# A delta recurrence with the sequence index innermost, sums by three additions, and its 16 blocks written out

### Which function is being tuned?

```python
def out_step(M, xs):
    qt, kt, vt = xs
    yt = jnp.einsum('bhnde,bhne->bhnd', M, qt)
    Mk = jnp.einsum('bhnde,bhne->bhnd', M, kt)
    kouter = kt[..., None, :]
    M = M - alpha * (Mk[..., None] * kouter) + beta * (vt[..., None] * kouter)
    return (M, yt)
```

### What was edited?

The tiles of the recurrence get the sequence index as the last axis in place of `e`. The sum over `e` on VectorE, one reduction, becomes three additions in place that halve the rows (4, 2, 1 of 8 slices). The copies of ScalarE and the operand of `sum_y` follow the new layout. The loops over blocks on TensorE, ScalarE and VectorE become Python loops, so that all 16 blocks are written out with constant semaphore values.

```diff
-            kwq = sbt("kwq", [P, 2, 3, SUB, NS, B, DH])
-            mkq = sbt("mkq", [P, 2, (NS + 1) * SUB, B, DH])
+            kwq = sbt("kwq", [P, 2, 3, SUB, NS, DH, B])
+            mkq = sbt("mkq", [P, 2, (NS + 1) * SUB, DH, B])
...
-            state = sbt("state", [P, 2, B, DH])
+            state = sbt("state", [P, 2, DH, B])
...
-                with engine.Fori(0, (NBLK - 2) // 2) as i:
+                for i in range((NBLK - 2) // 2):
                     for k in range(2):
                         phase(i, k)
...
-                        rows = mkq[:, par, 0:NS * SUB].rearrange("p (n t) b e -> p e t n b", n=NS)
+                        rows = mkq[:, par, 0:NS * SUB].rearrange("p (n t) e b -> p e t n b", n=NS)
...
-                    phase(0, 0)
-                    phase(0, 1)
-                    with pe.Fori(1, (NBLK - 2) // 2) as i:
-                        for k in range(2):
-                            phase(i, k)
+                    loop(pe, phase)
...
-                            to = kwq[:, k, PLACE[m // 4]].rearrange("p t n b e -> p (t n b) e")
+                            to = kwq[:, k, PLACE[m // 4]].rearrange("p t n e b -> p e (t n) b")
                             e = 2 * (m % 4)
-                            act.activation(to[:, :, e:e + 2].rearrange("p n e -> p e n"),
-                                           bank[RING[m % EARLY]][:, :].rearrange("p (e n) -> p e n", e=2),
+                            act.activation(to[:, e:e + 2],
+                                           bank[RING[m % EARLY]][:, :].rearrange("p (e m b) -> p e m b", e=2, b=B),
                                            ACT.Identity).then_inc(spread_in, 1)
...
-                                    elif op == 1:
-                                        ins = dve.tensor_reduce(dot[:, part],
-                                                                mkq[:, par, (k + 1) * SUB:(k + 2) * SUB, bs, :], AX.X,
-                                                                ALU.add)
+                                    elif op < 3:
+                                        w = rows[:, :, 0:DH >> op]
+                                        ins = dve.tensor_tensor(w, w, rows[:, :, DH >> op:2 * DH >> op], ALU.add)
+                                    elif op == 3:
+                                        ins = dve.tensor_tensor(dot[:, part], rows[:, :, 0], rows[:, :, 1], ALU.add)
...
-                    steps(0, 0, 0)
-                    steps(1, 0, 1)
-                    with dve.Fori(1, NBLK // 2 - 1) as i:
-                        v.enter(i - 1, 2 * PER)
-                        for k in range(2):
-                            steps(i * 2 + k, i, k)
-                        v.leave(NBLK // 2 - 2)
-                    steps(NBLK - 2, NC - 1, 0)
-                    steps(NBLK - 1, NC - 1, 1)
+                    for n in range(NBLK):
+                        steps(n, n // 2, n % 2)
```

More of the change, by code:

```diff
@@ L1407, in build @@
             XQ, XW, XK = range(3)
-            kwq = sbt("kwq", [P, 2, 3, SUB, NS, B, DH])
-            mkq = sbt("mkq", [P, 2, (NS + 1) * SUB, B, DH])
+            kwq = sbt("kwq", [P, 2, 3, SUB, NS, DH, B])
+            mkq = sbt("mkq", [P, 2, (NS + 1) * SUB, DH, B])
             ub = sbt("ub", [P, 2, SUB, NS, B])
-            state = sbt("state", [P, 2, B, DH])
+            state = sbt("state", [P, 2, DH, B])
             dot = sbt("dot", [P, 2, SUB, HB])
-            outer = sbt("outer", [P, 2, SUB, HB, DH])
-            pair = sbt("pair", [P, 2, 2, HB, DH])
-            near = sbt("near", [P, 2, HB, DH])
+            outer = sbt("outer", [P, 2, SUB, DH, HB])
+            pair = sbt("pair", [P, 2, 2, DH, HB])
+            near = sbt("near", [P, 2, DH, HB])
             corr = sbt("corr", [P, 2, NP, HC])
@@ L1527, in _ @@
                     v.step(dve.memset(state[:, 0, :, :], 0.0))
-                    PER = NS * 7 * 2 - 1
                     def corrections(c, par, k):
@@ L1547, in steps @@
                         for k in range(NS):
-                            for op in range(7 if not (last and k == NS - 1) else 3):
+                            for op in range(9 if not (last and k == NS - 1) else 5):
                                 for part in range(2):
                                     bs = slice(part * HB, (part + 1) * HB)
-                                    now = state[:, k % 2, bs, :]
+                                    now = state[:, k % 2, :, bs]
                                     u = ub[:, par, :, k, bs]
-                                    nxt = state[:, (k + 1) % 2, bs, :]
+                                    rows = mkq[:, par, (k + 1) * SUB:(k + 2) * SUB, :, bs]
+                                    nxt = state[:, (k + 1) % 2, :, bs]
                                     if ready[part] is not None:
@@ L1559, in steps @@
                                         ins = dve.tensor_tensor(
-                                            mkq[:, par, k * SUB:(k + 2) * SUB, bs, :],
-                                            now.unsqueeze(1).broadcast_to((P, 2 * SUB, HB, DH)),
-                                            kwq[:, par, XQ:XW + 1, :, k, bs, :].rearrange("p x t b e -> p (x t) b e"),
+                                            mkq[:, par, k * SUB:(k + 2) * SUB, :, bs],
+                                            now.unsqueeze(1).broadcast_to((P, 2 * SUB, DH, HB)),
+                                            kwq[:, par, XQ:XW + 1, :, k, :, bs].rearrange("p x t e b -> p (x t) e b"),
                                             ALU.mult)
-                                    elif op == 1:
-                                        ins = dve.tensor_reduce(dot[:, part],
-                                                                mkq[:, par, (k + 1) * SUB:(k + 2) * SUB, bs, :], AX.X,
-                                                                ALU.add)
-                                    elif op == 2:
+                                    elif op < 3:
[3 more added lines that the diff above has]
+                                        ins = dve.tensor_tensor(dot[:, part], rows[:, :, 0], rows[:, :, 1], ALU.add)
+                                    elif op == 4:
                                         ins = dve.tensor_tensor(u, dot[:, part], u0[:, :, k, bs], ALU.add)
-                                    elif op == 3:
+                                    elif op == 5:
                                         if k == 0 and part == 0:
@@ L1573, in steps @@
                                         ins = dve.tensor_tensor(
-                                            outer[:, part], kwq[:, par, XK, :, k, bs, :],
-                                            u.unsqueeze(3).broadcast_to((P, SUB, HB, DH)), ALU.mult)
-                                    elif op == 4:
+                                            outer[:, part], kwq[:, par, XK, :, k, :, bs],
+                                            u.unsqueeze(2).broadcast_to((P, SUB, DH, HB)), ALU.mult)
+                                    elif op == 6:
                                         ins = dve.tensor_tensor(pair[:, part], outer[:, part, 0:2], outer[:, part, 2:4],
                                                                 ALU.add)
-                                    elif op == 5:
+                                    elif op == 7:
                                         ins = dve.tensor_tensor(near[:, part], now, pair[:, part, 0], ALU.add)
@@ L1582, in steps @@
                                         ins = dve.tensor_tensor(nxt, near[:, part], pair[:, part, 1], ALU.add)
-                                    if k == NS - 1 and op == 6 and part == 1:
+                                    if k == NS - 1 and op == 8 and part == 1:
                                         ins.then_inc(blk_done, 1)
@@ L1587, in steps @@
                                         ready[part] = v.value()
-                                if k == NS - 1 and op == 2:
+                                if k == NS - 1 and op == 4:
                                     dve.wait_ge(chain, v.value())
                                     corrections(c, par, par)
-                    steps(0, 0, 0)
-                    steps(1, 0, 1)
-                    with dve.Fori(1, NBLK // 2 - 1) as i:
-                        v.enter(i - 1, 2 * PER)
-                        for k in range(2):
-                            steps(i * 2 + k, i, k)
-                        v.leave(NBLK // 2 - 2)
-                    steps(NBLK - 2, NC - 1, 0)
-                    steps(NBLK - 1, NC - 1, 1)
+                    for n in range(NBLK):
+                        steps(n, n // 2, n % 2)
                     for k in range(NT // 4):
```

### Where does the old version spend its time?

One profiled execution on the slowest core, in us unless ns is written; L12 is line 12 of the kernel. 1 busy time (PEld: TensorE's weight loads), 2 busy tenths in 40 slices (PEclk: granted clock), 3 DMA queues, 4 the chain that ended last, 5 costly groups with the idle time before them and its releaser, 6 DMA issues. The chain is left out here.

```text
span 1482.7 us, 24037 instructions
## 1 busy us (share of the span) xinstructions
PE 1238.2 (84%) x6939; PEld 874.5 (59%) x6939; DVE 1091.4 (74%) x2812; ACT 881.4 (59%) x1493; POOL 130.1 (9%) x269
## 2 busy tenths in 40 slices
PE   3888888888774899999999979969999999714686
PEld 2455555555463677777787753457777777502465
DVE  6666766767559677777777773869988888696996
ACT  3555555555453789988898874656666666113342
POOL 0111111111013000000000000000000000001662
PEclk9999999999855899999999997989999999955888
DMA  5000000000000111111111100000000000000000
GB/s 185 1 1 1 0 0 0 0 0 0 1 1 0 53 44 43 47 44 42 42 50 42 43 15 0 1 1 1 1 0 0 0 0 0 0 15 1 8 21 28
DMA packets 21999, 27.25 MB, mean 18 GB/s; under 512 B 1680, under 2 KB 11520, under 8 KB 21952
## 3 DMA queue, kind: packets, MB, share of 16 engines
q1 hardware_dynamic: 21952, 26.67, 5.7%
HBM read 24.44 MB, written 2.23 MB: 18 GB/s over the span
## 5 line engine op out<-in xcount | busy, mean ns | idle before, releaser
L1086 DVE TENSOR_TENSOR ffn_hl<-ffnw_w1n,ffn_hh 128x512 fp32r<-128x512 f32 x256 | 171.9, 690 | 96.6 <-ACT ffn_hh L1068 91.3
L606 ACT ACTIVATE att_prob<-bank 128x384 f32<-128x384 f32 x256 | 111.6, 488 | 147.3 <-PE bank L433 147.3
L1062 ACT ACTIVATE ffnw_w1n<-bank,ffn_b1T 128x512 f32<-128x512 f32 x256 | 176.1, 688 | 28.3 <-PE bank L1028 17.1
L1503 ACT ACTIVATE delta_kwq<-bank 128x512 f32<-128x512 f32 x192 | 182.4, 1150 | 14.2 <-PE bank L1446 14.2
L685 DVE TENSOR_REDUCE att_mx<-bank 128x3 f32<-128x384 f32 x256 | 130.1, 551 | 56.6 <-PE bank L419 56.6
L1068 ACT ACTIVATE ffn_hh<-ffnw_w1n 128x512 fp32r<-128x512 f32 x256 | 162.2, 634 | 8.1
L1456 PE MATMUL bank<-delta_mkq,const 128*128 128x256 f32 x256 | 120.8, 640 | 5.5 <-DVE delta_corr L1534 5.5
L1446 PE MATMUL bank<-delta_kq,delta_sel 128*128 (+1 forms) x512 | 116.2, 381 | 0.0
L1026 PE MATMUL bank<-ffn_xh,ffn_w1h 128*128 (+1 forms) x256 | 102.0, 399 | 2.2 <-DVE ffnw_w2n L1127 2.2
L1446 PEld LDWEIGHTS bank<-delta_kq,delta_sel 128*128 128x128 f32 x512 | 96.2, 190 | 12.5
L1027 PE MATMUL bank<-ffn_xh,ffn_w1l 128*128 (+1 forms) x256 | 102.1, 399 | 0.0
(11 more groups left out here) (233 smaller groups left out, 2617.6 us busy)
## 6 DMA issues: line engine op xcount, KB each, us to landing
ffnw_w2n<-gates SPq DMA_DIRECT2D x64, 256.0 KB, 3.1
x<-in_L_attn_x SPq DMA_DIRECT2D x4, 512.0 KB, 6.3
ffnw_w2n<-in_L_ffn_w SPq DMA_DIRECT2D x1, 2048.0 KB
out_x<-x SPq DMA_DIRECT2D x8, 256.0 KB, 2.2
const<-in_const SPq DMA_DIRECT2D x1, 400.0 KB
fp_wdn<-in_L_ffn_w_down SPq DMA_DIRECT2D x1, 176.0 KB, 2.6
gates<-ffn_gT SPq DMA_DIRECT2D x8, 16.0 KB
fp_wgn<-in_L_ffn_w_gate SPq DMA_DIRECT2D x2, 64.0 KB, 1.8
```

Of the source, the lines that this page charges most:

```text
L606: act.activation(prob[:, g % 2, r, :], bank[A_BANK + r][:, 0:3 * P], ACT.Exp).then_inc(p_ready, 1)
L1062: act.activation(hid[:, n % 4, :], bank[n % 4][:, :], ACT.Gelu_apprx_tanh, bias=b1T[:, n:n + 1]).then_inc(hid_ready, 1)
L1086: dve.tensor_tensor(hl[:, n % 4, :], hid[:, n % 4, :], hh[:, n % 4, :].bitcast(F32), ALU.subtract).then_inc(hl_ready, 1)
L1503: act.activation(to[:, :, e:e + 2].rearrange("p n e -> p e n"), bank[RING[m % EARLY]][:, :].rearrange("p (e n) -> p e n", e=2), ACT.Identi ...
```

### How fast was the old version?

| what | value |
|---|---|
| median of three runs | 1484.91 us |
| profiled execution, own time / span | 1484.52 us / 1482.7 us |
| busy share of the span: TensorE / VectorE / ScalarE / GpSimd | 84% / 74% / 59% / 9% |
| granted TensorE clock, 1000 to 1260 us | 1.00 |
| TensorE / VectorE / ScalarE busy, 1160 to 1200 us | 40.00 / 34.95 / 24.64 us |
| L1503, ScalarE copies to `kwq`, 192 of 128x512 | 182.4 us, 1150 ns each |
| L1456, TensorE sum over `e`, 256 passes | 120.8 us, 640 ns each |
| VectorE idle ahead of L1559 and L1573 | 21.7 and 17.0 us, nearly all for the copies of L1503 |

### What happened to the run time?

The kernel now needs 1.6% less time.

The kernel after takes 1461.68 us (median of four runs, 1453.34 to 1465.98) against 1486.38 us for the kernel before (four runs); the ratio is 0.9837, with a 95% interval of 0.9804 to 0.9871, so 1.6% faster. The profiled execution took 1465.98 us with a span of 1463.8 us.

The account below looks back on a forecast made before the run. TensorE was taken to bound steady blocks at 18.51 us before, VectorE at about 16.8 us after. Blocks -17 and +2, last sum -4, first fills -3 make -22 us: 1463 us, range 1450 to 1479.

Parts of the forecast that it names:

- TensorE sets the pace before, VectorE after, at 16.8 us a block: Steady blocks of the recurrence: TensorE's 18.51 us falls to about 14.6 us of work, so VectorE bounds at about 16.8 us.
- The blocks give 15 us: Recurrence blocks: some ten go from 18.5 to 16.8 us, -17 us; the first two lose 1 us each, +2.
- The three additions cost 1.1 us a block over the reduction: VectorE's sum over `e`: additions take 0.93 us in place of the reduction's 0.66, or 1.1 us a block.
- VectorE's waits for copies shrink to those at the start: VectorE's waits for ScalarE's copies in the recurrence, 38.7 us before, should shrink to those of the start.
- The way to the other side: TensorE's sum passes stay at 0.47 us, its block at 18.5 us, VectorE's early blocks lengthen: 1487 us; no separate chance given.
- Writing out saves VectorE 0.75 us a block: VectorE's blocks need 15.84 us written out against 16.60 us in the loop, so writing out saves about 0.75 us each.
- The last sum gives 4 us: End of the recurrence: TensorE's last sum lies behind VectorE's end, so its cheaper passes give -4 us.
- The first fills give 3 us: Start of the recurrence: ScalarE copies the first fills in contiguous runs, no longer at 1150 ns each, -3 us.

### Why was the prediction right, and which of its terms were off?

The main cause of the measured gain is the access of TensorE's sum over `e`. Read with a step of 32 bytes, its 16 passes took 7.54 us a block and TensorE's work of 18.51 us set the pace; in runs of 64 bytes they take 3.72 us, and VectorE sets the pace at 16.6 us. This is shown from both sides, by two kernels changed in that one access alone, which makes them add other elements than they should. With the 32-byte step put back on TensorE alone, the changed kernel took 1483.28 us, a ratio of 1.001 (0.999 to 1.003) to the kernel before; with contiguous reads in that one place, the kernel before took 1460.88 us, 0.9865 (0.9834 to 0.9895), against 0.9837 (0.9804 to 0.9871) for the whole change. The Trainium skill, in "SBUF — State Buffer" (section "Door 1: The DMA port swizzle"), says that SBUF has lines of 16 bytes and that each access that crosses to a new line pays, so that a step is free up to four float32. The traces agree in direction: 0.47 us a pass at a step of eight float32, 0.233 us in runs.

The prediction forecast 1463 us; 1461.68 us was measured. The mechanism was right; that the number came within 1.3 us is luck in part, as two errors of about 4 us cancelled. Point by point:

- *TensorE sets the pace before, VectorE after, at 16.8 us a block.* Right: 16.60 us. (15.84 us for a written-out block and 1.1 us for the additions make 16.9, not 16.8; but the 15.84 us held 0.2 us at the entry of the loop. With the blocks of the kernel before written out, and nothing else, a block that nothing held took 15.63 us.)
- *The blocks give 15 us: 17 us from ten of them, less 2 us lost in the first two.* Too small: they gave 19 us. The ten blocks that had taken 18.50 us each fell to 16.60, which is 19 us. The first five took 84 us before and after: the first two lost 1.2 us, and the fourth and fifth, in which VectorE had already stood waiting before the change, won as much.
- *The three additions cost 1.1 us a block over the reduction.* Right: 0.90 against 0.66 us a step, 1.0 us a block. What the prediction did not ask is what a reduction would cost in the new layout: 575 in place of 411 ns, so that with one reduction put back the kernel took 1465.86 us, 0.9861 (0.9820 to 0.9902), no better.
- *VectorE's waits for copies shrink to those at the start.* Right: 38.7 to 10.9 us. Past the start the copies were only the last link behind TensorE. With copies slowed to 1156 ns again the changed kernel took 1459.88 us, 0.9836 (0.9819 to 0.9852), with 1.3 us more of such waits; with fast copies and the 32-byte step they came back to 30 us.
- *The way to the other side: runs of 64 bytes with jumps are no better than steps of 32 bytes.* It did not happen: the 16 passes took 3.72 us in runs, and the same when read without a jump.
- *Writing out saves VectorE 0.75 us a block.* Taken from the old loop, and too small for the new body. With the loops put back the changed kernel took 1493.48 us, 1.0072 (1.0047 to 1.0098): a pair of blocks takes 39.1 in place of 33.2 us, over half of the difference a stop of 3.0 to 3.3 us at each turn of the loop. The predicted sum wasn't hurt, since it used the written-out price. Alone, the writing out gave nothing: 1484.74 us, 1.0017 (0.9995 to 1.0039), as TensorE still set the pace.
- *The last sum gives 4 us.* Mis-sized: it went from 7.74 to 6.54 us, 1.2 us. TensorE had been idle ahead of it, 5.5 us before the change and 9.6 us after, and in both kernels it began at a granted clock of 0.50, the 1.2 GHz level. There a pass in runs took 0.43 us, not 0.23, while the pass with the step took 0.46 us, as at the full clock. Another 0.7 us came from VectorE's last block, so that the end gave 1.9 us.
- *The first fills give 3 us.* Mis-sized: 1.0 us up to the first block and 0.5 us inside it. ScalarE's copies fell from 1150 to 604 ns, but then each waited for TensorE, 0.27 us, and they followed one another every 0.86 us. Start and end together gave 2.9 us in place of 7, and the blocks made up the missing 4 us.

So the additions and the writing out hang together. With the sum's access changed alone, the kernel with loops and the reduction was as fast as the whole change (1460.88 us); with the additions in the loop, the loop costs more than the layout gives.

### What carries over to other kernels?

Read the pace of a matmul group from its total in the timeline and compare it with another of the same shape: here a factor of two at the same clock was the operand's step, and one access was worth the whole change. A wait "for a copy" names the last link only; ask who fed the copy. When the bound moves to an engine, price that engine's loop anew with the new body. When TensorE goes idle, look up the granted clock of its next work before pricing it: here a sum behind 1.75 us of idling took 3.72 us, one behind 9.58 us took 6.54.

### What did the runs show of the hardware?

A float32 pass of 256 columns read at a step of 32 bytes costs the same at either clock: 0.47 us at a granted clock of 1.00, and 0.46 us at 0.50, the 1.2 GHz level. In runs it costs 0.233 us at 1.00 and 0.43 us at 0.50. The prices at 0.50 are those of seven passes inside the last sums. Before, the windows of the clock (columns as above), then what the timeline shows of the sum up to 1280 and up to 1283 us:

```profile
1278.00:1282.00 4.00, 3.82 (x8) 2.67 (x9) 0.12 (x1) 0.00 (x0) 0.00 (x0) 0.50 0.00 0
1282.00:1283.00 1.00, 1.00 (x4) 0.65 (x3) 0.00 (x0) 0.00 (x0) 0.00 (x0) 0.50 0.00 0
...
1278.18 2.19 PE L1456 MATMUL bank<-delta_mkq,const 128*128 128x256 f32 x4 [5.46 <-DVE delta_corr L1534]
...
1278.18 5.43 PE L1456 MATMUL bank<-delta_mkq,const 128*128 128x256 f32 x11 [5.46 <-DVE delta_corr L1534]
```

and after, up to 1264 and up to 1267 us:

```profile
1262.00:1266.00 4.00, 3.83 (x9) 3.11 (x10) 0.12 (x1) 0.00 (x0) 0.00 (x0) 0.50 0.00 0
1266.00:1267.00 1.00, 1.00 (x3) 0.76 (x3) 0.00 (x0) 0.00 (x0) 0.00 (x0) 0.50 0.00 0
...
1262.17 2.08 PE L1456 MATMUL bank<-delta_mkq,const 128*128 128x256 f32 x4 [9.58 <-DVE delta_corr L1529]
...
1262.17 5.06 PE L1456 MATMUL bank<-delta_mkq,const 128*128 128x256 f32 x11 [9.58 <-DVE delta_corr L1529]
```

ScalarE's writes with a step of 32 bytes cost 1150 ns for 512 elements against 604 ns in runs, and VectorE's reduction of 256 elements 575 ns over slices 64 bytes apart against 411 ns over contiguous elements: in these three operations all three engines pay for a step in SBUF.

VectorE stopped for 3.04 to 3.30 us at every turn of the loop with the additions in it, and for 0.45 to 0.49 us with the reduction. With the additions five packets of instructions moved in each turn, one of them inside the stop; with the reduction none moved. The Trainium skill, in "Runtime: NRT & Kernel Launch" (section "Instruction fetch mechanics"), says that a taken branch whose target lies outside the two instruction pages held forces a load of that page before the engine goes on; the place of the stops and the time of the packets agree with that, and no run here varied the length of the body by itself.
